# Reordering a prologue: warm-up matmuls, tile-by-tile first norm, norms on GpSimd, 18 maxima ahead of step 0

## The chip, the cores and the metric

The kernel runs on one NeuronCore of one Trainium2 chip. The metric is the device time of one execution in microseconds (us). Engines are called as in the profile: PE is TensorE (PEld its weight loads), DVE is VectorE, ACT is ScalarE, POOL is GpSimd, and SP is the engine that issues most DMAs. All arithmetic but two small matmuls is in float32, much of it in the float32 form "fp32r" that PE streams in one pass.

## The reference

The input x has 4 batches of 512 rows of 128 numbers. What is computed:

```python
xn = layernorm(x)                                   # no gain, no bias
q, k, v = heads(xn @ Wq.T), heads(xn @ Wk.T), heads(xn @ Wv.T)      # 16 heads of 8
attn = softmax(where(|i - j| <= 128, q @ k.T * 8**-0.5, -inf))      # banded, per head
s = (attn @ v, heads joined) @ Wo.T
e = argmax(xn @ centroids.T)                        # one of 8 experts for each row
y = xn + relu((layernorm(xn) * ln_g[e] + ln_b[e]) @ w1[e].T + b1[e]) @ w2[e].T + b2[e]
out = x + s * silu(alpha * y + (1 - alpha) * xn)    # alpha = sigmoid(chosen affinity)
```

The first layernorm feeds everything; the second normalises xn once more before the experts.

## The kernel before, in words

**Units and steps.** Attention runs over 16 units, one for each batch b (4) and group g of 4 heads; a unit has 4 steps, one for each tile of 128 keys, so there are 64 steps t. In a step PE computes transposed scores for 4 heads (`score`, L492), ACT takes exponentials (`exponentials`, L993), POOL cuts the band (`mask`, L1179 and L1185), and two steps later PE multiplies by the values (`weighted`, L507). A softmax needs a maximum for each query; it is found by a pass of its own: 12 "maxima items" for a unit, each a matmul of queries by keys into one of 3 PSUM banks (`maxima_item`, L471) and a reduction by DVE (`maxima`, L701). When a unit's 12 items are through, its maxima are turned (task `max_t`), copied by ACT and sent by a DMA (`place_m`, L1042) as a 97th contraction row beneath the queries. Items run ahead of the scores: 21 before step 0, then 3 in each step (`first_item`, L94).

**Tasks.** Side work (projections of later batches, values, turning and output products) goes through one PSUM bank, MISC, as an ordered list `tasks` (L98), at most one a step; each waits until the one before has left the bank (`misc_empty`). The order of all work on each engine is written out by hand and is what the program says, as each engine executes its own list in order.

**The prologue.** SP issues the load of x for batch 0, the identity (needed by PE transposes), the projection weights `wqk`, then x for batches 1 to 3. DVE takes means and variances of a batch (`first_moments`, L668 and L671), POOL makes 1/sqrt (`first_rstd`, L1168 and L1169), DVE applies both to 4 tiles of a batch (`norm`, L683). PE turns the batch (`turn_x`, L430), ACT copies it out of PSUM to `xnT` (`turned_x`, L973). From batch 0's xnT PE makes "direct" queries for units 0 and 1 (`direct_q`, L438), direct keys for groups 0 to 3 (`direct_k`, L438) and the projected queries of batch 0 (`project`, L434). High parts are rounded by ACT (L958, L969, L984), low parts subtracted by DVE (L871, L883, L691), and each head's queries are masked out by `direct_q_heads`, two heads on DVE (L877) and two on ACT (L964). Then come the maxima items of unit 0, with batch turns, `values` of batch 0, the affinity of the experts and its turn in between, the first `max_t`, keys 2 and 3, and the items up to 20. At its start ACT clears four query buffers (`clear_q`, L1079). ACT also makes the second layernorm's 16 tiles (`second_norm`, L1074), 4 ahead of step 0 and 2 in each of steps 0 to 5. The expert stage stands after step 31, as a block of its own (`feed_forward`).

The order around the change, on PE (L604 to L638): turn 0, q 0, k 0, project, turn 1, k 1, q 1, items 0 to 3, turn 2, items 4 and 5, turn 3, item 6, values, items 7 and 8, affinity, items 9 to 11, turn of the affinity, max_t 0, k 2, items 12 and 13, k 3, items 14 to 20. An item n waits until maximum n - 3 is taken; item 0 also waits for four masked heads and the low part of key group 0.

Of the kernel before, what the change touches and what calls it, by code (L numbers as in the profile page):

```python
# [39 lines left out]
P = 128  # L40


def build(nc, x, w_attn, small, w_ffn, b2, ident_in, out):
# [31 lines left out]
    DIRECT = 2  # L75
    W1W, B1W, W2W = F, FC, FC * D
# [17 lines left out]
    def first_item(t):  # L94
        return AHEAD + PER_STEP * t
# [3 lines left out]
    for t in range(-1, STEPS + 8):  # L99
        u, kt = divmod(t, QT)  # L100
        g, b = u % G, u // G
        if t == -1:
            tasks += [(t, "affinity", 0), (t, "aff_turn", 0), (t, "max_t", 0)]
            continue
# [27 lines left out]
    with ExitStack() as ctx:  # L132
# [102 lines left out]
        rstd_done = sem("rstd_done")  # L235
        xn_done = sem("xn_done")
# [114 lines left out]
        def _(sp):  # L351
# [26 lines left out]
            def place_q(pair):  # L378
# [44 lines left out]
        def _(pe):  # L423
            def turn_x(b):
                dst = bank((0, 1, 2, 1)[b])
                pe.wait_ge(xn_done, b + 1)
                if b == 3:
                    pe.wait_ge(xnT_done, 2)
# [174 lines left out]

            pe.wait_ge(ident_in_s, 16)  # L604
# [29 lines left out]
            maxima_item(ITEMS)  # L634
            maxima_item(ITEMS + 1)
            direct_k(bank(2), 3)
            for n in range(ITEMS + 2, first_item(0)):
                maxima_item(n)  # L638
            for t in range(END):
# [5 lines left out]
                for j in range(4):  # L645
# [12 lines left out]
        def _(dve):  # L658
# [20 lines left out]

            def norm(b):  # L680
                dve.wait_ge(rstd_done, b + 1)
                for c in range(QT * b, QT * (b + 1)):
                    last = nc.vector.tensor_scalar(xn[:, c, :], xn[:, c, :], mv[:, c, 0:1], rstd[:, c:c + 1],  # L683
                                                   ALU.subtract, ALU.mult)
                last.then_inc(xn_done, 1)
# [194 lines left out]
            def direct_k_low(g, src):  # L880
# [64 lines left out]
        def _(act):  # L945
# [360 lines left out]
```

## Time and profile before

| | |
|---|---|
| median of 3 runs | 261.25 us (259.71 to 261.97) |
| the profiled execution | 261.29 us, of which the span of the trace 259.5 us |
| mean granted clock of that execution | 0.966 |
| PE busy | 229.1 us (88%), 1655 matmuls |
| DVE busy | 182.6 us (70%) |
| ACT busy | 177.9 us (69%) |
| POOL busy | 129.5 us (50%) |
| chain that ended last | PE 51%, DVE 19%, DMA 8%, issue 7%, ACT 6% |

Times count from the start of the span. "Busy" is what an engine's instructions took by the trace; the chain that ended last is followed back from the last instruction, each piece to what released it. The granted clock is that of PE: 1.00 is the upper level, 2.4 GHz, and 0.50 the lower, 1.2 GHz.

### The profile page before, as it was taken

The page shows a single profiled execution, that of the slowest core. Times are in us where ns is not written, and L with a number is a line of the kernel's source. Part 1 is how long each engine was busy: PE and PEld are TensorE (multiplying, and loading weights), DVE is VectorE, ACT ScalarE, POOL GpSimd, SP SyncE. Part 2 cuts the span into 40 slices and gives each one's busy share as a digit, 9 for nine tenths or more (in the row PEclk, how much of TensorE's full clock was granted, in tenths as well). Part 3 has the DMA queues.
Part 4 walks back from the last instruction along what each step waited for, and adds up shares of the span by engine and source line. Part 5 has one row for each costly group of instructions (what it writes and reads, how often), then busy time and mean ns, then how long its engine had stood idle before and what let it go on. Part 6 is the DMA issues. An engine that isn't in the chain of part 4 may idle for free.

```text
span 259.5 us, 5287 instructions
## 1 busy us (share of the span) xinstructions
PE 229.1 (88%) x1655; PEld 160.1 (62%) x1655; DVE 182.6 (70%) x439; ACT 177.9 (69%) x443; POOL 129.5 (50%) x174
## 2 busy tenths in 40 slices
PE   0596878899999999989989999989988999999961
PEld 0135446477656557556689999975666666674531
DVE  5869586979998776767676666676865687773612
ACT  8563335887857868668677767758764897788940
POOL 6495000433677677544135555545451955964620
PEclk9997686999999999999999999999997999999999
DMA  6931002285551649291001011116392010004101
GB/s 174 238 43 46 10 4 64 60 186 121 152 172 58 196 134 169 62 238 28 3 11 42 30 40 35 36 40 185 77 131 48 11 44 1 26 21 121 40 4 42
DMA packets 22086, 20.40 MB, mean 79 GB/s; under 512 B 2304, under 2 KB 17792, under 8 KB 22064
## 3 DMA queue, kind: packets, MB, share of 16 engines
q1 hardware_dynamic: 18112, 12.69, 22.8%
q10 hardware_dynamic: 2704, 4.87, 6.4%
q0 software_dynamic: 1248, 2.57, 3.2%
q8 instruction: 11, 0.18, 0.3%
q14 instruction: 11, 0.09, 0.1%
HBM read 9.74 MB, written 5.13 MB: 57 GB/s over the span
## 4 chain that ended last, share of the span: by engine, by line
PE 51%; DVE 19%; DMA 8%; issue 7%; ACT 6%; DVEq 5%; ACTq 1%; SPq 1%; POOL 0%
PE ps L492 13%; PE ps L507 11%; PE ps L471 11%; DMA qst<-mT 7%; DVE mneg L701 7%; DVEq L800 4%; DVE pool_ws L808 4%; PE ps L438 3%; ACT probs L993 2%; PE ps L434 2%; PE ps L542 2%; DMA xn<-in_x_dram 2%; PE ps L450 2%; PE ps L576 1%; PE ps L586 1%
## 5 line engine op out<-in xcount | busy, mean ns | idle before, releaser
L993 ACT ACTIVATE probs<-ps 128x256 f32<-128x256 f32 (+1 forms) x256 | 100.1, 442 | 43.2 <-PE ps L492 41.8
L701 DVE TENSOR_REDUCE mneg<-ps 128x1 f32<-128x384 f32 (+1 forms) x192 | 103.7, 596 | 30.9 <-PE ps L471 30.4
L492 PE MATMUL ps<-qst,kst 97*128 97x256 f32 (+1 forms) x256 | 90.5, 367 | 4.5 <-DMA qst<-mT 3.8
L471 PE MATMUL ps<-kst,qst 96*128 96x256 f32 (+1 forms) x256 | 72.0, 339 | 1.9 <-DVE mneg L701 1.6
L492 PEld LDWEIGHTS ps<-qst,kst 97*128 97x128 f32 x256 | 48.7, 194 | 40.3 <-ACT probs L993 20.1
L471 PEld LDWEIGHTS ps<-kst,qst 96*128 96x128 f32 x256 | 48.1, 202 | 10.6 <-DVE mneg L701 5.7
L1179 POOL TENSOR_SCALAR_AFFINE_SELECT probs<-probs 128x512 f32<-128x512 f32 x48 | 31.1, 648 | 45.8 <-ACT probs L993 45.4
L1185 POOL TENSOR_SCALAR_AFFINE_SELECT probs<-probs 128x512 f32<-128x512 f32 x48 | 30.6, 638 | 38.8 <-ACT probs L993 38.8
L507 PE MATMUL ps<-probs,vp 128*32 128x256 f32 (+1 forms) x512 | 47.7, 448 | 0.5 <-ACT oT L1002 0.3
L1190 POOL DMA_INDIRECT f_dram<-ysb,dest x23 | 22.9, 995 | 26.1 <-DVE ysb L818 26.1
L576 PE MATMUL ps<-pool_ws 128*128 128x128 f32 x184 | 25.0, 279 | 1.4 <-DVE zT L833 0.8
L564 PE MATMUL ps<-zT,pool_ws 128*128 (+1 forms) x184 | 24.5, 276 | 0.1
L1056 ACT ACTIVATE pool_ws<-wall 128x640 f32 x24 | 17.7, 738 | 8.9 <-DVE ysb L818 8.7
L576 PEld LDWEIGHTS ps<-pool_ws 128*128 128x128 f32 x184 | 22.3, 192 | 1.8 <-DVE zT L833 1.0
L564 PEld LDWEIGHTS ps<-zT,pool_ws 128*128 128x128 f32 x184 | 22.4, 192 | 0.6 <-issue 0.6
L808 DVE TENSOR_SCALAR pool_ws<-ps,pool_ws 128x128 f32<-128x128 f32 x46 | 14.1, 347 | 11.6 <-PE ps L564 7.7
L507 PEld LDWEIGHTS ps<-probs,vp 128*32 128x32 f32 x512 | 10.3, 108 | 13.2 <-issue 6.8
L1243 POOL DMA_INDIRECT z_dram<-zrow,slot x16 | 16.0, 1000 | 2.8 <-issue 2.8
L1048 ACT ACTIVATE pool_ws<-ps,pool_ws 128x128 f32<-128x128 f32 x46 | 14.5, 365 | 2.7 <-issue 2.6
L430 PE MATMUL ps<-ident,xn 128*128 128x128 f32 x16 | 3.1, 326 | 10.1 <-DVE xn L683 10.1
L803 DVE COPY pool_ws<-wall 128x516 f32 x25 | 10.7, 428 | 1.1 <-PE ps L586 0.7
L717 DVE RECIPROCAL rden<-ps 128x16 f32<-128x16 f32 x16 | 4.0, 251 | 10.3 <-PE ps L542 10.2
(123 smaller groups left out, 221.3 us busy)
## 6 DMA issues: line engine op xcount, KB each, us to landing
wall<-in_w_ffn_dram ACTq DMA_DIRECT2D x8, 514.0 KB, 3.8
qst<-qhl SPq DMA_DIRECT2D x84, 32.0 KB
kst<-khl SPq DMA_DIRECT2D x9, 256.0 KB, 5.9
xn<-in_x_dram SPq DMA_DIRECT2D x8, 256.0 KB, 3.4
z_dram<-pool_ws SPq DMA_DIRECT2D x1, 1483.5 KB, 11.9
pool_ws<-z_dram SPq DMA_DIRECT2D x1, 1483.5 KB, 7.5
zrow<-f_dram SPq DMA_DIRECT2D x4, 256.0 KB, 3.5
out_dram<-zT SPq DMA_DIRECT2D x3, 256.0 KB, 2.9
```

The costliest lines, as they stand in the source:

```text
L471: mm = nc.tensor.matmul(ps[:, SM + n % RINGS, w * i:w * (i + 1)], qst[0:96, r, j, P * qt:P * (qt + 1)], kst[0:96, b % 2, g, P * lo:P * hi] ...
L492: nc.tensor.matmul(ps[:, st_bank(n), 0:P * (hi - lo)], kst[0:97, b % 2, g, P * kt:P * (kt + 1)], qst[0:97, u % QRING, j, P * lo:P * hi], s ...
L507: mm = nc.tensor.matmul(ps[32 * j:32 * j + 32, PV, P * lo:P * hi], lhs_v(QT * b + kt, 4 * g + j), probs[:, t % RING, j, 0:P * (hi - lo)], ...
L564: mm = nc.tensor.matmul(ps[:, 2 * par + c // 2, P * (c % 2):P * (c % 2) + P], stage1[par][:, P * c:P * (c + 1)], zT[:, bass.ds(j * P, P)], ...
L576: mm = nc.tensor.matmul(ps[:, 4 + par, 0:P], hid[par][:, P * c:P * (c + 1)], stage2[par][:, P * c:P * (c + 1)], start=(c == 0), stop=(c == ...
L701: nc.vector.tensor_reduce(dst, src, AX.X, ALU.max, negate=True).then_inc(s_max, 1)
L808: last = nc.vector.tensor_scalar(hid[par][:, P * c:P * (c + 1)], ps[:, 2 * par, P * c:P * (c + 1)], stage1[par][:, F + c:F + c + 1], 0.0, ...
L993: nc.scalar.activation(probs[:, t % RING, j, 0:P * (hi - lo)], ps[:, st_bank(n), 0:P * (hi - lo)], ACT.Exp, scale=SCALE).then_inc(exp_done, 1)
L1056: nc.scalar.activation(stage2[par], wall_flat[:, bass.ds(e * WW + O_W2, ST2)], ACT.Copy).then_inc(w2_staged, 1)
L1179: last = nc.gpsimd.affine_select(out=v, in_=v, compare_op=ALU.is_ge, fill=0.0, base=0, pattern=[[0, 4], [1, P]], channel_multiplier=-1)
L1185: nc.gpsimd.affine_select(out=v, in_=v, compare_op=ALU.is_ge, fill=0.0, base=0, pattern=[[0, 4], [-1, P]], channel_multiplier=1).then_inc( ...
L1190: nc.gpsimd.indirect_dma_start(out=f_dram, out_offset=bass.IndirectOffsetOnAxis(ap=dest[:, j:j + 1].bitcast(U32), axis=0), in_=ysb[:, j % ...
```

## The change

The loads of x for all 4 batches are issued ahead of the identity and `wqk`. PE begins with 64 bf16 matmuls of the constant tile `ones_b`. Batch 0's norm signals after each tile, its transposes wait tile by tile, and DVE rather than ACT copies batch 0's xnT. The norms of batches 1 to 3 move from DVE to POOL. Items 0 to 2 stand directly behind key group 1, ahead of the turn of batch 1. The heads of unit 1 are all masked by ACT. `max_t` 0 comes ahead of the affinity. 18 items stand ahead of step 0 and steps 0 to 2 take 4 each. `second_norm` runs in steps 2 to 7, 3 tiles each. POOL makes the second 1/sqrt after its constants and sets the ones row of the second key buffer in step 3. SP sends the high parts of the first projected queries without waiting for the low part.

```diff
+    WARM = 64
+    FIRST = ITEMS + 6
     def first_item(t):
-        return AHEAD + PER_STEP * t
+        return min(AHEAD + PER_STEP * t, FIRST + 4 * t)
...
-            tasks += [(t, "affinity", 0), (t, "aff_turn", 0), (t, "max_t", 0)]
+            tasks += [(t, "max_t", 0), (t, "affinity", 0), (t, "aff_turn", 0)]
...
-            load_x(0)
+            for b in range(B):
+                load_x(b)
             sp.dma_start(ident[:], ident_in).then_inc(ident_in_s, 16)
             sp.dma_start(wqk, w_attn).then_inc(proj_in, 16)
-            for b in range(1, B):
-                load_x(b)
...
+                    sp.wait_ge(hi_done, 1)
+                    q_slots(pair, Q_HI)
                     sp.wait_ge(lo_done, 1)
+                    q_slots(pair, Q_LO)
+                    return
...
+                    if b == 0:
+                        pe.wait_ge(xn0_done, c + 1)
                     mm = nc.tensor.transpose(dst[:, P * c:P * (c + 1)], xn[:, QT * b + c, :], ident[:])
...
+            pe.wait_ge(consts_set, 1)
+            for _ in range(WARM):
+                nc.tensor.matmul(bank(MISC)[:, 0:P], ones_b[:], ones_b[:], start=True, stop=True)
             pe.wait_ge(ident_in_s, 16)
             turn_x(0)
             pe.wait_ge(xnT_done, 1)
             pe.wait_ge(proj_in, 16)
             direct_q(bank(4), 0)
             direct_k(bank(5), 0)
-            project(bank(0), 0, 0).then_inc(qk0_full, 1)
+            project(bank(2), 0, 0).then_inc(qk0_full, 1)
+            direct_k(bank(6), 1)
+            for n in range(3):
+                maxima_item(n)
             turn_x(1)
-            direct_k(bank(6), 1)
+            maxima_item(3)
+            maxima_item(4)
             direct_q(bank(7), 1)
-            for n in range(4):
+            maxima_item(5)
+            turn_x(2)
+            for n in range(6, 9):
                 maxima_item(n)
-            turn_x(2)
-            maxima_item(4)
-            maxima_item(5)
-            turn_x(3)
-            maxima_item(6)
             pe.wait_ge(kd_done, 2)
             values(bank(6), 0).then_inc(v_full, 1)
-            maxima_item(7)
-            maxima_item(8)
+            maxima_item(9)
+            turn_x(3)
+            maxima_item(10)
+            maxima_item(11)
+            pe.wait_ge(qd_lo[1], 1)
+            task("max_t", 0)
             pe.wait_ge(xnT_done, B)
-            pe.wait_ge(qd_lo[1], 1)
             task("affinity", 0)
-            for n in range(9, ITEMS):
-                maxima_item(n)
-            task("aff_turn", 0)
-            task("max_t", 0)
             pe.wait_ge(lo_done, 1)
-            direct_k(bank(0), 2)
+            direct_k(bank(2), 2)
             maxima_item(ITEMS)
             maxima_item(ITEMS + 1)
-            direct_k(bank(2), 3)
+            task("aff_turn", 0)
+            direct_k(bank(0), 3)
             for n in range(ITEMS + 2, first_item(0)):
                 maxima_item(n)
...
             first_moments(0)
             first_moments(1)
-            norm(0)
+            dve.wait_ge(rstd_done, 1)
+            for c in range(QT):
+                nc.vector.tensor_scalar(xn[:, c, :], xn[:, c, :], mv[:, c, 0:1], rstd[:, c:c + 1],
+                                        ALU.subtract, ALU.mult).then_inc(xn0_done, 1)
...
+            dve.wait_ge(xnT_full, 1)
+            nc.vector.tensor_copy(xnT[:, 0:S], bank(0)).then_inc(xnT_done, 1)
             first_moments(2)
-            norm(1)
-            first_moments(3)
             dve.wait_ge(hmask_made, 1)
             direct_q_low(0, bank(4))
+            direct_k_low(0, bank(5))
             direct_q_heads(0, (0, 1))
-            direct_k_low(0, bank(5))
-            norm(2)
-            low_part(0, 0, bank(0)).then_inc(lo_done, 1)
-            for n in range(3):
-                maxima(n)
-            norm(3)
-            for n in range(3, 5):
+            maxima(0)
+            maxima(1)
+            first_moments(3)
+            for n in range(2, 7):
                 maxima(n)
             direct_k_low(1, bank(6))
+            low_part(0, 0, bank(2)).then_inc(lo_done, 1)
+            maxima(7)
+            maxima(8)
             direct_q_low(1, bank(7))
-            for n in range(5, ITEMS):
+            for n in range(9, ITEMS):
                 maxima(n)
-            direct_q_heads(1, (0, 1))
...
-            direct_q_heads(1, (2, 3))
             act.wait_ge(v_full, 1)
             values(0, bank(6)).then_inc(v_done, 1)
+            turned_x(3)
+            direct_q_heads(1, range(4))
+            task("max_t", 0)
+            place_m(0)
             task("affinity", 0)
+            direct_k_high(2, bank(2))
             task("aff_turn", 0)
-            task("max_t", 0)
-            direct_k_high(2, bank(0))
-            place_m(0)
-            direct_k_high(3, bank(2))
-            act.wait_ge(rstd2_done, 1)
-            for c in range(NT // 4):
-                second_norm(c)
+            direct_k_high(3, bank(0))
...
-                for c in range(NT // 4 + 2 * t, NT // 4 + 2 * t + 2):
-                    if c < NT:
-                        second_norm(c)
+                if t == 2:
+                    act.wait_ge(rstd2_done, 1)
+                for c in range(max(0, 3 * (t - 2)), min(NT, 3 * (t - 1))):
+                    second_norm(c)
...
+            first_rstd(0)
+            first_rstd(1)
+            first_rstd(2)
+            norm(1)
+            norm(2)
+            first_rstd(3)
+            norm(3)
...
+            second_root()
             for t in range(END + 1):
+                if t == 3:
+                    pool.wait_ge(p_masked, 3)
+                    nc.gpsimd.memset(raw(kst[96:97, 1, :, :]), 1.0).then_inc(kst_ones, 1)
+                    pool.wait_ge(kst_ones, 2)
```

`norm` on POOL is the same four `tensor_scalar` instructions as on DVE, and `second_root` the four instructions of L1211 to L1214.

## Rows read from the trace of the kernel before

**Rows 1.** Windows: start:end, length, busy us (count) by engine, granted clock, DMA share, GB/s

```profile
8.90:14.00 5.10, 4.39 (x16) 1.28 (x16) 4.01 (x22) 1.51 (x3) 2.96 (x6) 1.00 1.24 187
...
18.00:22.00 4.00, 3.09 (x18) 1.62 (x12) 2.78 (x6) 1.73 (x3) 3.83 (x4) 1.00 0.14 33
22.00:26.00 4.00, 2.78 (x14) 2.34 (x14) 3.90 (x8) 1.57 (x3) 1.21 (x5) 0.65 0.21 49
26.00:30.00 4.00, 4.00 (x17) 1.90 (x17) 1.51 (x4) 1.74 (x6) 0.00 (x0) 0.50 0.07 16
30.00:34.00 4.00, 3.30 (x23) 1.51 (x22) 2.76 (x6) 1.32 (x6) 0.00 (x0) 0.99 0.01 4
34.00:38.00 4.00, 2.65 (x9) 1.21 (x6) 3.66 (x8) 1.76 (x5) 0.00 (x0) 0.86 0.01 2
38.00:42.00 4.00, 4.00 (x14) 3.18 (x13) 3.85 (x9) 1.15 (x3) 0.00 (x0) 0.50 0.00 0
```

**Rows 2.** Timeline, first batch: start us, us, engine, line, operation, count, idle before

```profile
2.31 1.53 SPq L353 DMA_DIRECT2D xn<-in_x_dram  x3
...
5.25 1.05 POOL L1169 TENSOR_TENSOR rstd<-vare,mhalf 128x4 f32<-128x4 f32 x1
...
6.49 0.87 DVE L668 BATCH_NORM_STATS2 stats<-xn 128x6 f32<-128x128 f32 x4 [1.66 <-DMA xn<-in_x_dram]
...
7.70 1.08 DVE L683 TENSOR_SCALAR xn<-xn,mv,rstd 128x128 f32<-128x128 f32 x4
...
10.05 0.60 ACT L973 ACTIVATE xnT<-ps 128x512 f32<-128x512 f32 x1 [0.82 <-PE ps L430]
```

**Rows 3.** Timeline, matmuls at either clock

```profile
10.70 3.63 PE L438 MATMUL ps<-xnT,wqk 128*32 128x512 f32 x12 [0.69 <-ACT xnT L973]
...
14.26 2.08 PE L434 MATMUL ps<-xnT,wqk 128*128 128x512 f32 x2
...
16.80 1.95 PE L438 MATMUL ps<-xnT,wqk 128*32 128x512 f32 x12
...
24.27 2.07 PE L450 MATMUL ps<-wqk,xnT 128*128 128x128 f32 x8 [0.59 <-DVE kst L883]
```

**Rows 4.** Timeline, from the low part of the queries to item 0

```profile
13.38 0.69 DVE L871 TENSOR_TENSOR khl<-ps,khl 32x512 fp32r<-32x512 f32 x1 [1.02 <-ACT khl L958]
...
14.88 1.32 ACT L964 ACTIVATE qst<-khl,hmask 96x512 fp32r<-96x512 f32 x2
...
18.68 0.91 PE L471 MATMUL ps<-kst,qst 96*128 96x256 f32 x5
```

**Rows 5.** Timeline, a memset of POOL beside a norm of DVE

```profile
20.04 1.80 POOL L1218 MEMSET kst<- 1x2048 f32 x1
...
20.89 1.69 DVE L683 TENSOR_SCALAR xn<-xn,mv,rstd 128x128 f32<-128x128 f32 x4
```

**Rows 6.** POOL's instructions by form, whole span: count, busy us, mean ns, idle before

```profile
L1179 POOL TENSOR_SCALAR_AFFINE_SELECT probs<-probs 128x512 f32<-128x512 f32 x48 | 31.1, 648 | 45.8 <-ACT probs L993 45.4
...
L1256 POOL TENSOR_TENSOR zrow<-zrow,alpha 128x512 f32<-128x512 f32 x4 | 4.2, 1039 | 0.0
...
L1168 POOL TENSOR_SCALAR vare<-mv 128x4 f32<-128x4 f32 x4 | 0.9, 230 | 4.6 <-DVE mv L671 4.6
...
L1213 POOL TENSOR_SCALAR vare<-rstd 128x16 f32<-128x16 f32 x1 | 0.4, 351 | 0.1
```

**Rows 7.** Timeline, the last maxima ahead of step 0 and in it

```profile
35.78 5.83 DVE L701 TENSOR_REDUCE mneg<-ps 128x2 f32<-128x512 f32 x11
```

**Rows 8.** Timeline, first scores of steps 0, 1 and 3, and second norms on ACT

```profile
38.88 0.41 PE L492 MATMUL ps<-qst,kst 97*128 97x256 f32 x1
...
43.13 0.68 ACT L1074 ACTIVATE zrow<-xn,rstd 128x128 f32<-128x128 f32 x2
...
43.35 0.51 PE L492 MATMUL ps<-qst,kst 97*128 97x384 f32 x1
...
51.96 0.39 PE L492 MATMUL ps<-qst,kst 97*128 97x256 f32 x1
```

More of the change, by code:

```diff
@@ L235, in build @@
         rstd_done = sem("rstd_done")
+        xn0_done = sem("xn0_done")
         xn_done = sem("xn_done")
@@ L424, in turn_x @@
             def turn_x(b):
[L425 to L428, printed above, removed]
+                dst = bank(b % 2)
+                if b >= 1:
+                    pe.wait_ge(xn_done, b)
+                if b >= 2:
+                    pe.wait_ge(xnT_done, b - 1)
                 for c in range(QT):
+                    if b == 0:
+                        pe.wait_ge(xn0_done, c + 1)
                     mm = nc.tensor.transpose(dst[:, P * c:P * (c + 1)], xn[:, QT * b + c, :], ident[:])
@@ L650, in _ @@
                         score(t, j)
-                        if more and j < PER_STEP:
+                        if more and first_item(t) + j < first_item(t + 1):
                             maxima_item(first_item(t) + j)
@@ L678, in stat_count @@
                 return counted[0]
[L680 to L685, printed above, removed]
             def low_part(b, which, src):
@@ L972, in turned_x @@
                 act.wait_ge(xnT_full, b + 1)
-                nc.scalar.activation(xnT[:, S * b:S * (b + 1)], bank((0, 1, 2, 1)[b]), ACT.Copy).then_inc(xnT_done, 1)
+                nc.scalar.activation(xnT[:, S * b:S * (b + 1)], bank(b % 2), ACT.Copy).then_inc(xnT_done, 1)
             def high_part(b, which, src):
@@ L1084, in _ @@
             clear_q(2)
-            turned_x(0)
             direct_q_high(0, bank(4))
@@ L1089, in _ @@
             act.wait_ge(qk0_full, 1)
-            high_part(0, 0, bank(0))
+            high_part(0, 0, bank(2))
+            direct_k_high(1, bank(6))
             turned_x(1)
-            direct_k_high(1, bank(6))
             direct_q_high(1, bank(7))
             turned_x(2)
-            turned_x(3)
-            direct_q_heads(1, (2, 3))
             act.wait_ge(v_full, 1)
             values(0, bank(6)).then_inc(v_done, 1)
+            turned_x(3)
+            direct_q_heads(1, range(4))
+            task("max_t", 0)
+            place_m(0)
             task("affinity", 0)
+            direct_k_high(2, bank(2))
             task("aff_turn", 0)
-            task("max_t", 0)
-            direct_k_high(2, bank(0))
-            place_m(0)
-            direct_k_high(3, bank(2))
-            act.wait_ge(rstd2_done, 1)
-            for c in range(NT // 4):
-                second_norm(c)
+            direct_k_high(3, bank(0))
             for t in range(END + 1):
@@ L1200, in _, with norm, second_root @@
             pool.wait_ge(pool_step, steps[0])
+            def norm(b):
+                pool.wait_ge(rstd_done, b + 1)
+                for c in range(QT * b, QT * (b + 1)):
+                    last = nc.gpsimd.tensor_scalar(xn[:, c, :], xn[:, c, :], mv[:, c, 0:1], rstd[:, c:c + 1],
+                                                   ALU.subtract, ALU.mult)
+                last.then_inc(xn_done, 1)
+            def second_root():
+                link(nc.gpsimd.tensor_tensor(rstd2[:], rstd[:], rstd[:], ALU.mult))
+                link(nc.gpsimd.tensor_tensor(rstd2[:], rstd2[:], mv[:, :, 1], ALU.mult))
+                link(nc.gpsimd.tensor_scalar(vare[:], rstd2[:], EPS, None, ALU.add))
+                nc.gpsimd.tensor_tensor(rstd2[:], vare[:], mhalf[:], ALU.pow).then_inc(rstd2_done, 1)
+                pool.wait_ge(rstd2_done, 1)
             def first_rstd(b):
@@ L1207, in _ @@
                            ).then_inc(pre_made, 1)
-            for b in range(B):
-                first_rstd(b)
-            pool.wait_ge(rstd_done, B)
-            link(nc.gpsimd.tensor_tensor(rstd2[:], rstd[:], rstd[:], ALU.mult))
-            link(nc.gpsimd.tensor_tensor(rstd2[:], rstd2[:], mv[:, :, 1], ALU.mult))
-            link(nc.gpsimd.tensor_scalar(vare[:], rstd2[:], EPS, None, ALU.add))
-            nc.gpsimd.tensor_tensor(rstd2[:], vare[:], mhalf[:], ALU.pow).then_inc(rstd2_done, 1)
-            pool.wait_ge(rstd2_done, 1)
+            first_rstd(0)
[5 more added lines that the diff above has]
+            norm(3)
+            pool.wait_ge(xn_done, B - 1)
             nc.gpsimd.memset(raw(kst[96:97, 0, :, :]), 1.0).then_inc(kst_ones, 1)
             pool.wait_ge(kst_ones, 1)
-            nc.gpsimd.memset(raw(kst[96:97, 1, :, :]), 1.0).then_inc(kst_ones, 1)
-            pool.wait_ge(kst_ones, 2)
             link(nc.gpsimd.memset(before[:], 1.0))
```

4 lines of the change are left out of this document (2 added, 2 removed).

## The prediction

> **What bounds the kernel now.** I read the slices of the page first, for where PE is not busy, then windows over the first 60 us, then the timeline of that stretch, and last the chain. PE is busy 88% of the span and above 90% from step 2 on, and the chain runs mostly through it, so what happens ahead of step 0 passes whole into the time, as long as the steps keep their pace. The slack is in the first 39 us: step 0 begins at 38.88 [rows 8]. Three things lie there. First, PE does nothing until the turn of batch 0, whose xnT is copied at 10.05 and ends at 10.65 [rows 2]. Second, PE is slow: the same 12 projections of 512 columns take 3.63 us at 10.70 and 1.95 us at 16.80 [rows 3]. The first window of rows 1 shows a granted clock of 1.00 there, but no matmul had run ahead of it; the durations say 1.2 GHz up to 16.3 at least. The record itself falls to 0.50 twice [rows 1]: by the means of the windows near 23.2 (0.65 over 22 to 26), until 30.1, and near 36.9 (0.86 over 34 to 38), until after 42. Third, PE, DVE and ACT take turns: in 18 to 22 and in 34 to 38 PE is busy 3.09 and 2.65 of 4 us, while DVE takes maxima at 0.53 each (5.83 / 11) [rows 1, 7].
>
> **The first batch.** x of batch 1 lands at 6.47, where DVE's statistics start after 1.66 us of waiting [rows 2], because it was issued at 2.31 behind the identity and the weights. Now it is issued one place behind batch 0 (0.5 us later), and by the bytes ahead of it lands near 5.3. DVE ends those statistics at 6.6, the rstd of batch 0 has been ready since 6.30 (5.25 + 1.05 [rows 2]), and norm 0 runs 6.7 to 7.8 against 7.70 to 8.8. The identity lands behind 1 MB of x, near 7.2, and the weights near 8.0: still ahead of their use. The transposes of three tiles go while the norm runs, the last at 8.1; the small mask reduction stands between, and DVE's copy ends at 8.95 (8.3 + 0.65, priced like DVE's subtraction from PSUM, 0.69 [rows 4], less a little). **That is 1.7 us ahead of 10.65.** It is DVE and not ACT since ACT is at its clears until 9.2.
>
> **The warm-up.** 64 pairs of a weight load and a 128-column bf16 matmul are not in the trace. The nearest row is the float32 pair of 128 columns at the lower clock, 2.07 / 8 = 0.26 us [rows 3]; bf16 streams half as much, so 0.13, and 0.065 at the upper clock. From 1.35 on, with the clock rising somewhere in 5 to 8 us, the 64 end near 7.8, beside the norm and so nearly free. Bounds: 4.2 us if all are fast (ends 5.6, nothing hidden is missing), and the float32 price for all, 0.26 then 0.13, which ends at 13.1. With a warm clock q 0 and k 0 take 1.95 in place of 3.63 and the projection 0.95 in place of 2.08 [rows 3]: **2.8 us more.** What PE then waits for is ACT: high part of q at 10.1, of k at 11.1, low part by DVE to 12.45, two heads on DVE (0.9) to 13.4 and two on ACT (1.32 [rows 4]) to 13.1. Item 0 starts at 13.45 against 18.68 [rows 4], 5.2 earlier.
>
> **Norms on POOL.** DVE loses 1.08 + 1.11 + 1.69 = 3.9 us. POOL must do three batches, 12 instructions of 128 columns with two operands from a column. Cheapest: 0.25 each (the 4-column operation takes 0.23 [rows 6]). Dearest: the 4- and 16-column rows, 0.230 and 0.351, grow by 0.010 a column, which makes 1.4 at 128. The masks (512 columns in 0.648) and the product (1.039) [rows 6] grow by 1 to 2 ns a column, and they are of a like size of tile, so I take 0.42. POOL makes rstd 2 until 11.6, norm 1 until 13.3, norm 2 until 15.0, then waits for the statistics of batch 3, which DVE now does between maxima (to 16.4), rstd until 17.7, norm 3 until 19.4. Queued behind turn 1, 2 and 3 on PE are items 3, 6 and 10. PE reaches the turns near 14.8, 17.7 and 21.4, so POOL is early by 1.5, 2.7 and 2.0 us and the move costs nothing; that cover is gone from about 0.6 us an instruction.
>
> **From item 0 to step 0**, walked through with 0.42 for an item on PE, 0.53 for a maximum, 1.0 for a group of six projection matmuls, 0.6 for a turn, 0.6 for a copy on ACT and 0.69 for a subtraction: maxima 0 and 1 by 15.1, statistics of batch 3 to 16.4, maxima 2 to 6 by 19.2, key 1 and the low queries to 20.6, maxima 7 and 8 to 21.6, unit 1's low part to 22.3, maxima 9 to 11 by 24.0. ACT now masks four heads of unit 1 (4 x 0.66) from 22.7 to 25.4, and the copy of max_t 0 is queued behind, then the affinity (PE waits for MISC), key 2, items 12 and 13, the affinity's turn, key 3 (kd at 31.6), items 14 to 17. The last three wait for DVE, and the first score stands at 33.0. **Against 38.88 that is 5.9 us** at a warm clock, though 3 maxima (1.6 us) of it are only put off. SP's 12 query DMAs start 4 us earlier and are done near 24, ahead of step 1; the x loads ahead of the weights are counted above.
>
> **Steps 0 to 2** carry 12 items in place of 9. The trace has 13.1 us for them (38.88 to 51.96), with step 0 at the lower clock, 4.47 us [rows 8]. Warm, step 0 is DVE's: 4 maxima and routing, 3.8. Step 1 gains the absent second norms (0.68 at 43.13, ahead of the high part that everything then waited for [rows 8]) and pays a maximum; step 2 pays 0.5. Sum 12.7, a gain of 0.4. In steps 2 to 7 ACT has 3 second norms for 2, and the 4 that stood ahead of step 0 come into the steps: 4 x 0.34 = 1.4 at most, nothing if ACT's slack takes it; I take 0.7. POOL's ones row (1.80 [rows 5]) in step 3 lies ahead of a mask that PE needs two steps later: nothing, 1.8 if that cover is gone. Steps from 3 on have the items they had.
>
> **The clock.** At a warm clock throughout: -5.9 - 0.4 + 0.7 = -5.6. But the record fell after stretches in which PE was busy 3.09 of 4 and 2.65 of 4 us [rows 1], and my walk has PE nearly idle from 22.8 to 25.7. A fall there makes affinity, keys 2 and 3, two items and a turn cost 3.3 us more on PE; DVE and ACT cover about half of it with their own waits, going by rows 1, where 26 to 30 at 0.50 left DVE 2.5 of 4 us idle and 38 to 42 left it none. One fall: +1.4. **Forecast -4.2 from 261.29, the profiled execution, which stands 0.04 from the median: 257.1 us.**
>
> A rule speaks against one part. The rows say that POOL is slow: 0.648 us for 512 columns of a mask. The Trainium skill, "GPSIMD Engine Reference", section "When to use GPSIMD" (Engine selection), would keep elementwise work on a tile on VectorE and calls GpSimd about twice as slow for two inputs. By that, an estimate from the page, a tile would cost 2 x 0.27 = 0.54 us, norm 3 would end near 20.8 and the sum would stay as it is.
>
> **Rivals.**
> (B) The clock stays up through the prologue: 261.29 - 5.6 = 255.7. For it, the items are denser early on; against it, both falls in rows 1. Chance 0.28.
> (C) POOL is the new bound, which ends slower. At 1.4 us an instruction (the growth of 0.010 a column) norm 1 ends at 17.2, norm 2 at 22.8, rstd 3 at 24.0 and norm 3 at 29.6. The turn of batch 3, at 21.4 otherwise, comes 7.9 us late, with items 10 and 11, max_t, affinity and all that follows behind it, and an idle PE makes the fall of the clock sure; -4.2 + 7.9 = +3.7, 265.0. It decides from 0.6 us an instruction. For it: the two small rows, and that sharing happens: DVE's norm took 1.69 us in place of 1.08 beside POOL's memset [rows 2, 5]. Against it: every 512-column row. Chance 0.08. The same page of the Trainium skill, section "Key points", says that GpSimd shares its SBUF interfaces with VectorE and contends with DVE instructions that use two ports or two SBUF inputs; rows 5 agree, with 1.69 against 1.08.
> (D) The warm-up overstays at the float32 price: ends 13.1, xnT at 14.3, 5.3 later; -4.2 + 5.3 = +1.1, 262.4. Against it, the bf16 weight loads are half as wide in bytes. Chance 0.05.
> (E) The clock falls twice, as before, the second time over steps 0 to 2 (+1.4), and the second norms cost their full 1.4 (+0.7): 259.2. Chance 0.17.
> The forecast keeps 0.42.
>
> **How the numbers follow.** I call 1% (2.6 us) what a measurement of this kernel can tell from no change. Faster by more, under 258.6: 0.38 of the forecast's 0.42, B whole, 0.02 of E: 0.68. Slower by more, over 263.9: C's 0.08 and 0.01 of D. Within: 0.23. The range reaches from B with 1.9 us of a better walk, 253.8, to 260.8, over E and its bounds; C and D and a little lie outside.
>
> **What would show it.** First transposes between 7 and 8.2, xnT of batch 0 done near 9.0; the first q and k projections at 2.0 us for 12; item 0 at 13.5 and first score at 33 (to 35 with a fall); POOL's norm at 0.42 us an instruction and ended by 19.4; PE's turns not waiting for POOL; step 3 beginning near 46 to 47.5 against 51.96; ACT busier in steps 2 to 7. The prediction is wrong if the norms on POOL hold back a turn, if the 64 matmuls end after 8.5, or if the steps run slower than before by more than the 0.7 us put down to second norms.

## The result and the profile after

The changed kernel takes 259.34 us (median of 16 runs, 256.91 to 263.11) against 260.75 us before (16 runs beside it). The ratio is 0.9939, 95% interval 0.991 to 0.9969. That is a gain of 1.4 us, where 4.2 were forecast and 253.8 to 260.8 was the range: the time lies in the range, the change is a third of the forecast one. The ratios leave out executions more than 1.5% above the fastest of their kernel, and three of the profiled executions below (the changed kernel's second, a_norm_dve's and c_two_21's) are such ones.

The profiled execution took 260.18 us, span 258.4, against 261.29 and 259.5. Its first batch, from the timeline (start us, us, engine, line, operation, count, idle before):

```profile
1.26 6.50 PE L615 MATMUL ps<-ones_b 128*128 128x128 bf16 x64 [1.26 <-DVE ones_b L868]
...
6.35 1.11 DVE L895 TENSOR_SCALAR xn<-xn,mv,rstd 128x128 f32<-128x128 f32 x4 [0.34 <-POOL rstd L1175]
...
8.24 0.69 DVE L901 COPY xnT<-ps 128x512 f32<-128x512 f32 x1 [0.58 <-PE ps L439]
...
8.98 1.92 PE L447 MATMUL ps<-xnT,wqk 128*32 128x512 f32 x12 [0.78 <-DVE xnT L901]
...
11.56 6.55 POOL L1210 TENSOR_SCALAR xn<-xn,mv,rstd 128x128 f32<-128x128 f32 x8
...
13.37 0.92 PE L480 MATMUL ps<-kst,qst 96*128 96x256 f32 x5 [0.39 <-DVE qst L883]
...
15.06 0.66 PE L439 MATMUL ps<-ident,xn 128*128 128x128 f32 x4 [0.78 <-POOL xn L1210]
...
18.16 0.66 PE L439 MATMUL ps<-ident,xn 128*128 128x128 f32 x4 [0.73 <-POOL xn L1210]
...
22.71 1.12 PE L439 MATMUL ps<-ident,xn 128*128 128x128 f32 x4 [0.25 <-POOL xn L1210]
```

The 64 matmuls end at 7.76, xnT at 8.93 (10.65 before, [rows 2]), the projections run at the upper clock (1.92 against 3.63, [rows 3]) and item 0 starts at 13.37 against 18.68 [rows 4]. So far the times are as forecast. Then three turns of PE wait for POOL, whose norm takes 0.82 us an instruction (6.55 / 8), not 0.42: they wait 0.78, 0.73 and 0.25 us. Later in the prologue and in step 1:

```profile
24.90 0.68 DVE L707 TENSOR_REDUCE mneg<-ps 128x2 f32<-128x512 f32 x1
31.11 0.68 DVE L889 TENSOR_TENSOR kst<-ps,kst 32x512 fp32r<-32x512 f32 x1 [5.53 <-ACT kst L978]
...
35.72 0.28 PE L501 MATMUL ps<-qst,kst 97*128 97x256 f32 x1
...
39.28 0.40 PE L480 MATMUL ps<-kst,qst 96*128 96x256 f32 x2
...
42.18 0.37 PE L528 MATMUL ps<-ident,mneg 128*16 128x128 f32 x1 [2.50 <-DVE mneg L707]
...
48.30 0.39 PE L501 MATMUL ps<-qst,kst 97*128 97x256 f32 x1
```

The first score stands at 35.72, 3.2 us ahead of 38.88 [rows 8]. The turn of unit 1's maxima (L528, in step 1) waits 2.50 us for a maximum, and PE does nothing meanwhile. Step 3 begins at 48.30. Before, the same turn waited 0.72 us, for the low part of the queries, and step 3 began at 48.85:

```profile
45.18 0.28 PE L519 MATMUL ps<-ident,mneg 128*16 128x128 f32 x1 [0.72 <-DVE qhl L691]
...
48.85 0.39 PE L492 MATMUL ps<-qst,kst 97*128 97x256 f32 x1
```

The row at 51.96 in [rows 8] is step 4's, and the one at 43.35 is step 1's second score, not its first: each step has four scores, of 256 columns in steps 0, 3 and 4 and of 384 in steps 1 and 2. So steps 0 to 2 took 9.97 us before and 12.58 now, and of 3.2 us won 0.55 are left. Windows of the same stretch (start:end, length, busy us by engine, granted clock, DMA share, GB/s):

```profile
16.00:20.00 4.00, 2.61 (x15) 1.20 (x14) 3.15 (x10) 1.54 (x3) 3.81 (x6) 1.00 0.19 44
20.00:24.00 4.00, 3.38 (x15) 2.98 (x16) 3.17 (x6) 0.92 (x5) 3.94 (x5) 0.59 0.13 30
24.00:28.00 4.00, 1.61 (x13) 0.82 (x14) 1.29 (x2) 3.05 (x6) 3.48 (x10) 0.93 0.04 9
28.00:32.00 4.00, 4.00 (x21) 1.67 (x17) 0.86 (x2) 1.34 (x4) 1.93 (x1) 0.63 0.01 2
32.00:36.00 4.00, 2.39 (x12) 0.88 (x6) 2.97 (x6) 0.91 (x5) 0.00 (x0) 1.00 0.00 0
36.00:40.00 4.00, 3.68 (x18) 2.67 (x18) 3.48 (x9) 2.74 (x7) 0.64 (x1) 1.00 0.16 26
40.00:44.00 4.00, 1.82 (x7) 1.85 (x8) 3.26 (x7) 1.63 (x6) 0.53 (x1) 0.65 0.38 130
44.00:48.00 4.00, 4.00 (x16) 2.23 (x15) 3.12 (x9) 1.84 (x6) 0.84 (x3) 0.50 0.20 47
```

The clock falls three times, each time behind a stretch in which PE was idle much: 2.61 busy of 4 us, 1.61 of 4, 1.82 of 4. Such a stretch alone does not decide it: after 2.39 of 4, in 32 to 36, the clock stayed at 1.00 up to 40. From step 3 to the end of the span both kernels take the same: 210.1 us now, 210.65 before.

### The profile page after: what moved, and what is told of

Its sections match the earlier page's. It is cut to its first block, busy times and chain, and to the rows that moved or that the text cites. A ratio compares the mean times of both kernels' runs of the same rounds, so it can differ in the third digit from the quotient of the medians.

```text
span 258.4 us, 5418 instructions
## 1 busy us (share of the span) xinstructions
PE 231.3 (90%) x1719; PEld 165.0 (64%) x1719; DVE 178.7 (69%) x426; ACT 179.0 (69%) x444; POOL 138.3 (54%) x186
## 3 DMA queue, kind: packets, MB, share of 16 engines
q1 hardware_dynamic: 18112, 12.69, 22.7%
## 4 chain that ended last, share of the span: by engine, by line
PE 65%; DVE 9%; ACT 8%; DMA 7%; POOL 5%; issue 3%; ACTq 0%; DVEq 0%
PE ps L501 14%; PE ps L516 12%; PE ps L480 11%; PE ps L585 8%; PE ps L573 8%; DMA qst<-mT 7%; POOL xn L1210 4%; DVE mneg L707 4%; ACT probs L1002 3%; PE ps L615 3%; PE ps L551 2%; PE ps L443 2%; ACT zrow L1083 1%; PE ps L447 1%; PE ps L560 1%
## 5 line engine op out<-in xcount | busy, mean ns | idle before, releaser
L480 PE MATMUL ps<-kst,qst 96*128 96x256 f32 (+1 forms) x256 | 70.6, 331 | 2.1 <-DVE mneg L707 1.6
L1185 POOL TENSOR_SCALAR_AFFINE_SELECT probs<-probs 128x512 f32<-128x512 f32 x48 | 31.1, 648 | 47.8 <-ACT probs L1002 47.4
L480 PEld LDWEIGHTS ps<-kst,qst 96*128 96x128 f32 x256 | 47.3, 200 | 10.1 <-DVE mneg L707 6.5
L1196 POOL DMA_INDIRECT f_dram<-ysb,dest x23 | 22.6, 982 | 25.6 <-DVE ysb L824 25.6
L1065 ACT ACTIVATE pool_ws<-wall 128x640 f32 x24 | 17.7, 738 | 7.2 <-DVE ysb L824 7.0
L551 PE MATMUL ps<-ident,oT 128*128 128x128 f32 x64 | 9.8, 276 | 1.7 <-ACT oT L1011 0.8
```

Source lines behind the costliest of these rows:

```text
L480: mm = nc.tensor.matmul(ps[:, SM + n % RINGS, w * i:w * (i + 1)], qst[0:96, r, j, P * qt:P * (qt + 1)], kst[0:96, b % 2, g, P * lo:P * hi] ...
L1065: nc.scalar.activation(stage2[par], wall_flat[:, bass.ds(e * WW + O_W2, ST2)], ACT.Copy).then_inc(w2_staged, 1)
L1185: last = nc.gpsimd.affine_select(out=v, in_=v, compare_op=ALU.is_ge, fill=0.0, base=0, pattern=[[0, 4], [1, P]], channel_multiplier=-1)
L1196: nc.gpsimd.indirect_dma_start(out=f_dram, out_offset=bass.IndirectOffsetOnAxis(ap=dest[:, j:j + 1].bitcast(U32), axis=0), in_=ysb[:, j % ...
```

## The experiments

Every kernel ran beside the kernel before. "Step 0" and "step 3" are the starts of their first scores in its profiled execution; the clock is the mean granted clock over all its runs. For the kernel before, 0.967 is the mean of three sets beside the others, which lie between 0.960 and 0.970.

| kernel | items ahead | step 0 | step 3 | steps 0 to 2 | ratio (95%) | clock |
|---|---|---|---|---|---|---|
| before | 21 | 38.88 | 48.85 | 9.97 | 1 | 0.967 |
| changed | 18 | 35.72 | 48.30 | 12.58 | 0.994 (0.991 to 0.997) | 0.962 |
| changed, again | 18 | 35.54 | 48.00 | 12.46 | 0.996 (0.992 to 0.999) | 0.961 |
| a_21_ahead | 21 | 37.06 | 46.67 | 9.61 | 0.979 (0.973 to 0.985) | 0.970 |
| a_filler | 18 | 36.28 | 48.53 | 12.25 | 0.996 (0.992 to 1.000) | 0.965 |
| b_18_ahead | 18 | 38.00 | 48.92 | 10.92 | 0.998 (0.993 to 1.002) | 0.968 |
| a_norm_two | 18 | 32.32 | 44.84 | 12.52 | 0.975 (0.968 to 0.981) | 0.971 |
| a_norm_dve | 18 | 38.55 | 50.95 | 12.40 | 0.999 (0.995 to 1.003) | 0.960 |
| a_no_warm | 18 | 35.68 | 48.10 | 12.42 | 0.990 (0.985 to 0.994) | 0.976 |
| c_two_21 | 21 | 36.36 | 45.95 | 9.59 | 0.981 (0.974 to 0.987) | 0.974 |
| d_items_first | 18 | 35.29 | 46.67 | 11.38 | 0.988 (0.982 to 0.995) | 0.967 |
| e_all | 21 | 35.49 | 45.45 | 9.96 | 0.978 (0.971 to 0.985) | 0.973 |
| f_routing_late | 18 | 35.77 | 48.40 | 12.63 | 0.996 (0.991 to 1.001) | 0.958 |
| g_all_no_warm | 21 | 37.51 | 46.51 | 9.00 | 0.989 (0.981 to 0.997) | 0.969 |

**The items ahead.** Theory 1: putting three items off costs more than it saves, since the turn of unit 1's maxima needs item 23 done in the very step that now computes it. Rival: the items cost the same in either place.

```diff
-    FIRST = ITEMS + 6
+    FIRST = AHEAD
```

> The changed kernel with 21 maxima items ahead of step 0 and 3 in every step, as before the change; all else of the change stays. Theory 1 (the turn of unit 1's maxima in step 1 waits for item 23, which the new rule puts into that same step: 2.5 us of idle PE at 39.7 to 42.2, then a lower clock until 48): the first score comes 1.5 us later than the changed kernel's 35.7, but the wait is gone and step 3 begins near 46.5 in place of 48.3, so about 1.5 us faster than the changed kernel, ratio to the kernel before near 0.988. Theory 2 (three reductions of 0.53 us cost DVE the same wherever they stand): the same time as the changed kernel, ratio 0.994.

Step 0 comes 1.3 us later, as it must, and step 3 comes 1.6 us earlier, at 46.67. The turn of the maxima waits 0.85 us for the low part of the queries, as it did before the change, and not for a maximum:

```profile
43.04 0.28 PE L528 MATMUL ps<-ident,mneg 128*16 128x128 f32 x1 [0.85 <-DVE qhl L697]
```

The ratio, 0.979, is lower than expected, and its interval lies clear below the changed kernel's. So the rival falls: the items do not cost the same in either place. The profiled executions show 1.6 us of it, at step 3; the rest is not located. The other direction, on the kernel before alone:

```diff
     def first_item(t):
-        return AHEAD + PER_STEP * t
+        return min(AHEAD + PER_STEP * t, ITEMS + 6 + 4 * t)
...
-                        if more and j < PER_STEP:
+                        if more and first_item(t) + j < first_item(t + 1):
```

> The kernel before the change with one part of it: 18 items ahead of step 0, 4 in each of steps 0 to 2. Theory 1: the first score comes 1.6 us earlier (37.3), PE then waits about 2.5 us for item 23 in step 1, and step 3 begins at 49 to 50 against 48.85: ratio 1.000 to 1.005. Theory 2: the items cost the same in either place, 1.000. A view in which fewer items ahead is a gain says 0.994.

```profile
44.45 0.27 PE L519 MATMUL ps<-ident,mneg 128*16 128x128 f32 x1 [2.50 <-DVE mneg L701]
```

The same 2.50 us of wait stands in a kernel that has nothing else of the change, and step 3 begins 0.07 us later than without it, although step 0 was earlier by 0.9 and this execution kept the upper clock through steps 0 to 2. The ratio, 0.998, has an interval that holds 1.000 and 0.994 alike, so it does not show by itself which view of the total is right. In every kernel with 18 items ahead steps 0 to 2 took 10.9 to 12.6 us, in every one with 21 they took 9.0 to 10.0. In the two pairs that differ by this alone, the items put off are worth 1.3 and 0.9 us of step 0 (changed kernel and a_21_ahead, before and b_18_ahead) and cost 3.0 and 0.95 us in steps 0 to 2; in the first pair the lower clock in step 2 (0.50 over 44 to 48) is part of the cost.

What fills the 2.5 us is DVE's list: routing, the low part of the queries, then the maxima of items 22 and 23. I moved the first of these.

```diff
-                if t < PREFIX_AT:
-                    routing(t)
+                if t == 1:
+                    routing(0)
+                    routing(1)
+                elif t == 2:
+                    routing(2)
+                elif t < PREFIX_AT:
+                    pass
```

> The changed kernel with DVE's first routing stage (three instructions, 1.05 us) behind the maxima of step 1 in place of ahead of the low part of the projected queries. If PE's wait in step 1 is for DVE's list, it shrinks from 2.5 to 1.5 us and the step 3 comes 1 us earlier (or 1.5, if the clock then stays up), ratio 0.990. If PE waits for something else there, such as ACT, it stays 2.5 us and the ratio 0.995.

The wait is 1.85 us in place of 2.50. It is 1.85 in the second execution of the changed kernel too, but there the clock was lower ahead of it (0.64 over 36 to 40); in this run it was 1.00, as in the execution with 2.50, and the turn comes 0.6 us earlier (41.58 against 42.18). So DVE's list is likely part of the wait. Step 3 (48.40) and the ratio did not move, and what the wait is worth does not follow from this run.

**The clock in step 1.** To keep PE occupied while it waits:

```diff
+                        if t == 1:
+                            pe.wait_ge(v_done, 1)
+                            for _ in range(24):
+                                nc.tensor.matmul(bank(PV)[:, 0:P], ones_b[:], ones_b[:], start=True, stop=True)
```

> The changed kernel with 24 more bf16 matmuls of the constant tile, into the idle bank of the weighted sums, ahead of the turn of unit 1's maxima in step 1 (their result is overwritten). They take about 2.4 us at 0.1 us each, beside the wait of 2.5 us. If the lower clock from 41.2 to 48 is what step 1 and 2 lose by, the granted clock stays at 1.00 there in most runs and the time falls by 1.5 to 2 us, ratio near 0.988. If the wait alone is the loss, or the clock falls anyway, the ratio stays at 0.994; if the filler ends after the wait, 0.996.

The 24 matmuls took 1.51 us, the wait shrank to 0.25, and the clock stayed at 1.00 from before their start (42.3) to 48. But it had been at 0.50 up to 42, in step 0 and step 1, and step 3 began at 48.53:

```profile
36.00:40.00 4.00, 4.00 (x12) 2.96 (x12) 2.68 (x6) 1.15 (x3) 0.00 (x0) 0.50 0.00 0
40.00:44.00 4.00, 3.81 (x34) 3.60 (x33) 3.40 (x8) 2.25 (x5) 0.65 (x1) 0.73 0.45 132
44.00:48.00 4.00, 3.35 (x18) 2.15 (x20) 3.63 (x9) 2.94 (x9) 1.62 (x3) 1.00 0.22 51
```

The ratio is that of the changed kernel. Work for PE's own sake did not pay here; that the clock after them was kept up by them is not shown, as it had risen ahead of them and the falls come at other times in each execution.

**POOL's price.** Theory 1: POOL's 0.82 us for a tile holds back the turns. The same norm by two instructions over four tiles:

```diff
-                for c in range(QT * b, QT * (b + 1)):
-                    last = nc.gpsimd.tensor_scalar(xn[:, c, :], xn[:, c, :], mv[:, c, 0:1], rstd[:, c:c + 1],
-                                                   ALU.subtract, ALU.mult)
-                last.then_inc(xn_done, 1)
+                c = slice(QT * b, QT * (b + 1))
+                link(nc.gpsimd.tensor_tensor(xn[:, c, :], xn[:, c, :], mv[:, c, 0:1].broadcast_to([P, QT, D]),
+                                             ALU.subtract))
+                nc.gpsimd.tensor_tensor(xn[:, c, :], xn[:, c, :], rstd[:, c].unsqueeze(2).broadcast_to([P, QT, D]),
+                                        ALU.mult).then_inc(xn_done, 1)
```

> The changed kernel, but POOL makes each of the three norms by two instructions over 512 columns (subtract the mean, multiply by rstd, both operands repeated along the row) in place of four over 128. A product over 512 columns with a repeated operand took 1.04 us, so 2.2 to 2.4 a batch in place of 3.26. Theory 1 (POOL holds back the turns of batches 1 to 3): the turn of batch 3 starts near 21 in place of 22.7, the first score 1 to 2 us earlier than 35.7, ratio 0.989 to 0.992. Rival (the turns waited only 0.8, 0.7 and 0.25 us, and DVE and ACT take it up): first score within 0.5 us, ratio 0.994.

```profile
18.62 1.04 POOL L1210 TENSOR_TENSOR xn<-xn,mv 128x512 f32<-128x512 f32 x1
19.74 1.04 POOL L1212 TENSOR_TENSOR xn<-xn,rstd 128x512 f32<-128x512 f32 x1
...
21.35 0.60 PE L439 MATMUL ps<-ident,xn 128*128 128x128 f32 x4
```

A batch takes 2.16 us in place of 3.13 to 3.3, and the third ends at 20.8 in place of 22.7. The first score comes at 32.32, 3.4 us earlier, and the ratio is 0.975. The turn of batch 3 starts at 21.35 in place of 22.71 and no longer waits for POOL, so 1.4 of the 3.4 us are there by the turn. For the rest the clock is the likely cause, as it did not fall in the prologue of this execution, although PE was busy only 2.25, 2.87 and 2.41 of 4 us:

```profile
20.00:24.00 4.00, 2.25 (x17) 2.03 (x17) 3.91 (x8) 2.63 (x8) 3.67 (x7) 1.00 0.13 31
24.00:28.00 4.00, 2.87 (x21) 1.39 (x22) 0.29 (x2) 2.49 (x5) 3.75 (x5) 1.00 0.04 10
28.00:32.00 4.00, 2.41 (x13) 0.87 (x11) 3.21 (x6) 1.06 (x5) 0.06 (x1) 1.00 0.00 0
```

POOL's waits are gone with its cheaper norm, as theory 1 has it. How much that is worth is less sure. With 21 items ahead the same mend (c_two_21 against a_21_ahead) brings 0.7 us at step 0 and at step 3 and nothing in the ratio (0.981 against 0.979), where this run has 3.4 us and 0.975 against 0.994. And was it right to take the norms off DVE at all?

```diff
             first_moments(2)
+            norm(1)
...
             maxima(0)
+            norm(2)
             maxima(1)
             first_moments(3)
             for n in range(2, 7):
                 maxima(n)
+            norm(3)
```

(norm is DVE's again here, and POOL has none.)

> The changed kernel with the norms of batches 1 to 3 on DVE again (after the statistics of batch 2, after the first maximum and after maximum 6), 0.27 us a tile. If POOL's price (0.816 us an instruction) holds the prologue back by more than DVE's 3.3 us of work, this is faster than the changed kernel: first score near 34, ratio 0.989. If DVE is the bound of the prologue, as the prediction had it, the first score comes 1 to 3 us later than 35.7 and the ratio is 1.000 or above.

Probably. The first score comes at 38.55, and the ratio is 0.999. The profiled execution had the lower clock over most of 16 to 32, so not all of the 2.8 us is DVE's work; the ratio is 0.003 to 0.005 above that of the changed kernel, about 1 us, but its interval (0.995 to 1.003) overlaps that of the changed kernel beside it (0.992 to 0.999), so the difference is not shown clear of noise.

**The warm-up.**

```diff
-    WARM = 64
+    WARM = 0
```

> The changed kernel without the 64 matmuls of the constant tile. By the prediction's step (12 projections 1.95 in place of 3.63, a projection 0.95 in place of 2.08) the first score comes 2.8 us later and the ratio rises from 0.994 to 1.004. If what follows waits for POOL's norms anyway (turn of batch 1 from POOL at 15.1, of batch 2 at 18.2, of batch 3 at 22.7), the first score moves by less than 1 us and the ratio stays within 0.992 to 0.998.

The first 12 projections are slow again and the turn of batch 1 comes 1.1 us later than with the warm-up, that of batch 3 0.4 later and the first score not at all:

```profile
9.27 3.64 PE L447 MATMUL ps<-xnT,wqk 128*32 128x512 f32 x12 [0.78 <-DVE xnT L901]
...
16.14 0.60 PE L439 MATMUL ps<-ident,xn 128*128 128x128 f32 x4
...
23.12 0.66 PE L439 MATMUL ps<-ident,xn 128*128 128x128 f32 x4 [0.31 <-POOL xn L1210]
...
35.68 0.28 PE L501 MATMUL ps<-qst,kst 97*128 97x256 f32 x1
```

In the changed kernel the warm-up is worth nothing: the waits for POOL take up what it gives. It may even cost. The ratio without it is 0.990, below the expected range, and the median 257.69 us against 259.68 for the changed kernel beside it (0.996; the two intervals overlap by 0.002). Step 3 began only 0.2 us earlier, and what differs more is the mean clock, 0.976 against 0.961. Why it is higher without the warm-up is open. In the kernel with all mends, below, where POOL's norms are shorter, it is worth something: without it (g_all_no_warm) step 0 is 2.0 us and step 3 1.1 us later, the medians are 258.1 and 255.3 us, and the two ratios, 0.989 and 0.978, have intervals that just overlap.

> e_all without the 64 matmuls of the constant tile. If the warm-up was worthless only because POOL's norms held back the turns behind it, it matters here: first score 1 us or more later than e_all's, ratio 0.003 or more above e_all's. If the projections' 2.8 us are covered by other waits in any case, first score within 0.5 us of e_all's and the ratio within 0.003.

**DVE's idle stretch.** From 25.6 to 31.1 DVE waits in the changed kernel, as items 12 and on stand behind ACT's four heads, the affinity and key 2.

```diff
             task("max_t", 0)
+            for n in range(ITEMS, ITEMS + 3):
+                maxima_item(n)
             pe.wait_ge(xnT_done, B)
...
-            maxima_item(ITEMS)
-            maxima_item(ITEMS + 1)
+            maxima_item(ITEMS + 3)
...
+            direct_q_heads(1, (0, 1))
+            for n in range(ITEMS, ITEMS + 3):
+                maxima(n)
...
-            direct_q_heads(1, range(4))
+            direct_q_heads(1, (2, 3))
```

> The changed kernel with items 12 to 14 ahead of the affinity and of key group 2 on PE (they stood behind both), and two of unit 1's four heads masked by DVE again, so that these items can start. In the changed kernel DVE sits idle for 5.5 us (25.6 to 31.1) while PE waits for ACT's four heads and then does affinity and key 2. If that idle stretch is the third loss of the prologue, the first score comes 2.5 to 3.5 us earlier than 35.7 (near 32.7) and the ratio is near 0.984. If key 3, needed by step 0 and reached by PE and ACT only at 33.5, is what sets step 0, it comes at most 1 us earlier, ratio 0.991.

The three maxima do go into the gap (27.26 to 29.0), but the first score comes only 0.4 us earlier. It now waits for DVE's low part of key 3, at the end of the chain affinity, key 2, turn, key 3:

```profile
34.46 0.68 DVE L890 TENSOR_TENSOR kst<-ps,kst 32x512 fp32r<-32x512 f32 x1 [0.97 <-ACT kst L982]
...
35.29 0.36 PE L501 MATMUL ps<-qst,kst 97*128 97x256 f32 x1 [0.96 <-DVE kst L890]
```

DVE gets ahead, though, and step 3 comes 1.6 us earlier. So the expectation's second branch held for step 0 and the ratio, 0.988, lies between the two.

**Together.**

> Both mends together: norms on POOL by two instructions over 512 columns, and 21 items ahead of step 0. If the wait in step 1 and POOL's price are two separate losses, their gains add: first score near 33.5, step 3 near 43, ratio near 0.966 to 0.970. If norm_two's gain came of the clock, or the wait is hidden by what it freed, it lies within 0.002 of norm_two's 0.9745.

> All three mends: POOL's norm by two wide instructions, 21 items ahead of step 0, items 12 to 14 ahead of the affinity with two heads on DVE. If the three losses are separate: first score near 32.5, no wait for item 23 in step 1, step 3 near 42, ratio 0.965. If they overlap, 0.975 to 0.98.

The gains do not add in the ratios: 0.981 for two mends and 0.978 for three (median 255.28 us against 261.90 beside it), with 0.975 and 0.979 for the single ones. All four intervals overlap. Nor do they add at step 3's start. The single mends bring it from 48.30 to 46.67 (a_21_ahead), 44.84 (a_norm_two) and 46.67 (d_items_first), 6.7 us in all; two together bring it to 45.95 (c_two_21) and all three to 45.45 (e_all), 2.85 us. Both branches of c_two_21's expectation missed, and e_all's second branch, an overlap, held. The earliest, a_norm_two's, comes from the one profiled execution whose clock stayed up through the prologue. By its median e_all is the fastest version that I ran; that it beats a_norm_two is not shown.

**The changed kernel again.**

> The changed kernel itself, beside the others of this call, for the spread of its granted clock. If its small gain is a matter of the chip, the ratio to the kernel before is 0.985 or less here; if it is the kernel's, 0.992 to 0.996 again, with a mean granted clock below that of the kernel before by about 0.007.

Ratio 0.9955 (0.9919 to 0.9991) and mean clock 0.961, against 0.970 beside it: the small gain is the kernel's own. Its profiled execution has a span of 263.4 us, 5 more than the first, though its step 3 begins 0.3 us earlier. The windows of both around 195 us, first the changed kernel's execution of the result, then this one:

```profile
190.00:195.00 5.00, 2.97 (x25) 2.09 (x22) 1.94 (x5) 1.82 (x6) 3.00 (x4) 0.98 0.82 113
195.00:200.00 5.00, 5.00 (x30) 3.27 (x33) 2.97 (x5) 2.87 (x8) 0.63 (x1) 0.68 0.19 46
200.00:205.00 5.00, 5.00 (x43) 3.06 (x38) 3.97 (x10) 4.15 (x12) 4.40 (x6) 1.00 0.08 18
```

```profile
190.00:195.00 5.00, 3.00 (x21) 2.15 (x22) 1.94 (x5) 1.66 (x6) 2.92 (x4) 0.91 0.77 108
195.00:200.00 5.00, 5.00 (x23) 3.54 (x23) 2.58 (x4) 2.40 (x6) 0.64 (x1) 0.50 0.20 46
200.00:205.00 5.00, 5.00 (x23) 3.06 (x26) 2.87 (x5) 3.53 (x9) 3.26 (x4) 0.50 0.06 15
```

Both have PE idle for 2 us just ahead, waiting for the maxima of a unit to arrive by DMA. In one the clock is down for about 3 us, in the other for over 10: 43 matmuls in 200 to 205 against 23.

## Why the prediction was wrong

Taken on the profiled executions, the sum was -4.2 and the span moved by -1.1. By its own terms:

- **The first batch: right at its end.** xnT at 8.93 (8.95 forecast), weights and identity in time; the norm began 0.35 us sooner than forecast (6.35 against 6.7), and what stands between took that up.
- **The warm-up: right in its price, wrong in its worth.** The 64 end at 7.76 (7.8), the projections take 1.92 (1.95), item 0 starts at 13.37 (13.45). But the 2.8 us counted for the warm clock are lost again at the turns behind POOL: without the warm-up the first score stands at 35.68, with it at 35.72, and the median without it was lower, not higher.
- **Norms on POOL: a term that was mis-sized.** 0.816 us an instruction against 0.42. I priced 128 columns by the rows of 512 columns, but this instruction has two operations and takes both second operands from a column; the rows that I used have other operands, and the two small rows that I set aside as the dear end (1.4) have one operation with a constant. Which of these makes it dear no run separates. My own point of decision was 0.6. By the walk's own times it comes out later, near 0.7 (norm 3 from rstd at 17.7, or behind norm 2, against a turn at 21.4), and at 0.54 norm 3 would end near 19.9, not 20.8. The turns came at 15.06, 18.16 and 22.71, not at 14.8, 17.7 and 21.4: 1.3 us at the last. The sign of the move was probably right (a_norm_dve). The Trainium skill, "GPSIMD Engine Reference", "When to use GPSIMD", has about twice VectorE's time for two inputs, which gave 0.54; the measured ratio to DVE's 0.27 is 3.0, so here the measurement is above the page.
- **Step 0: 33.0 at a warm clock, 34.4 with the fall's 1.4, measured 35.72.** The gain was 3.2 in place of 4.5. How much of the 1.3 us is POOL's is not separated from the second fall of the clock: the three waits sum to 1.76 us, and the cheaper norm brought 0.7 us with 21 items ahead and 3.4 with 18.
- **Steps 0 to 2: the step that failed.** "Warm, step 0 is DVE's ... Sum 12.7, a gain of 0.4". My walk through step 1 added a maximum's price but never asked who waits for it: the turn of unit 1's maxima waits for item 23, and all of PE's list behind it. The only thing that I had everything wait for was the high part of the queries. The measured difference is +2.6 in place of -0.4. Step 0 itself did better than forecast: its 4.47 us ran to step 1's second score, by the first it took 3.7 before (38.88 to 42.6) and 2.55 now (35.72 to 38.27). Steps 1 and 2 took 10.0 us against 6.25: the turn's wait grew by 1.8 us (2.50 against 0.72), and step 2, at 0.53 of the clock in place of 1.00, takes 5.2 us against 3.35. That the 13.1 us end at step 4 and not at step 3 did not make the error, as I formed 12.7 from it by differences, but 12.7 is no forecast of steps 0 to 2, and that it lies near the measured 12.58 is chance. a_21_ahead, with the items back, takes 9.61 us, 0.4 less than before, and its ratio of 0.979 is a gain beyond the forecast one; b_18_ahead shows the wait by itself.
- **Second norms in steps 2 to 7: too dear.** 0.7 forecast, and from step 3 to the end 0.5 us less than before. That ACT's slack takes them fits this; no run isolates it.
- **The clock: right in kind, one fall too few.** One fall was priced in the prologue; there were two short ones, of 3 us each, and one more in steps 1 and 2.

Together: +1.3 at step 0, +3.0 in steps 0 to 2, -1.2 from step 3 on, which is the 3.1 us between -4.2 and -1.1.

Over all runs, 12 of 29 of the changed kernel had a mean granted clock under 0.960, and 13 of 65 of the kernel before. A straight line through time and clock within each set has a slope of about 200 us for 1.0 of clock. At a clock of 0.970 it gives 257.8 and 258.2 for the two sets of the changed kernel and 260.4 to 261.1 for the three of before. So, as an estimate from these lines, the new order is worth 2 to 3 us at a like clock, and its lower mean (0.961 against 0.967) gives about 1 us back. Where the lower mean lies is another question. In the two profiled executions, 0.956 and 0.966, it is 0.86 over the first 48 us in both and 1.00 from 48 to 190 in both; they differ in the last 6 to 7 us, 0.56 against 0.95, where PE is busy 1.8 us either way. So the wait in step 1 is not shown to lower the mean: a_21_ahead has 0.970 without it, but a_no_warm has 0.976 and a_norm_two 0.971 with it. It stays open.

## What to carry to other kernels

When work is put off from a prologue into the steps, look for the first consumer of the last item put off, and count the steps by their instructions, not by the nearest row: three items of 0.5 us, put off, moved item 23 into the very step whose turn needs it, and PE stood still there for 2.5 us. A move to GpSimd should be priced by a row of the same operation with the same operands, and one wide instruction with repeated operands may beat four narrow ones with column operands (2.16 against 3.13 us here). A warm-up was worth only what waited for PE next: here the next thing waited for another engine, and it was worth nothing.

## What the runs showed of the hardware

- GpSimd's two-operation tensor_scalar on 128 x 128 float32 with both scalars from a column takes 0.816 us in the mean, and a tensor_tensor on 128 x 512 with a repeated operand 1.04: 6.4 against 2.0 ns a column, for one instruction with two operations and one with one.

```profile
L1210 POOL TENSOR_SCALAR xn<-xn,mv,rstd 128x128 f32<-128x128 f32 x12 | 9.7, 816 | 0.1
```

- 64 pairs of weight load and 128-column bf16 matmul took 6.50 us from a cold start, 0.10 each, and 24 at the upper clock 1.51 us, 0.063 each.
- The spread between executions of this kernel goes with PE's clock: in the 16 runs of the result the correlation of time and mean clock is -0.90. An idle PE of 2 us near 193 us was followed by 3 us at the lower clock in one execution and by more than 10 in another, with 5 us between their spans and the same program.
